# Node chunks in pairs with squares on ScalarE, a gather of destination rows in three parts, and the short moves of listed rows on windows of 43 columns

**Profile.** The page is one execution under the profiler, slowest core; times in us unless marked ns, Lnnn a source line. Parts: engine busy times, 40 slices in busy tenths (PEclk is TensorE's granted clock), DMA queues, the critical chain, the costliest instruction groups (busy, mean ns, idle before and its releaser), DMA issues. The chain is left out here.

```text
span 3722.8 us, 24704 instructions
## 1 busy us (share of the span) xinstructions
PE 586.2 (16%) x3578; PEld 352.1 (9%) x3578; DVE 2055.1 (55%) x3755; ACT 574.7 (15%) x1342; POOL 1726.4 (46%) x1741
## 2 busy tenths in 40 slices
PE   1116600001172000000002022112023323100000
PEld 0003300000062000000001001111012111000000
DVE  2006778883078554553888546106746545868552
ACT  1007701110031000000001002123212222010000
POOL 6770067777700225655546671630142343052667
PEclk7558955555586555555555555555555555555555
DMA  5000022221000111222221100110000000010000
GB/s 171 13 12 0 0 80 72 76 72 20 13 0 0 44 21 14 23 24 15 85 51 22 50 10 3 47 46 0 1 6 3 4 6 5 37 18 3 8 8 9
DMA packets 100773, 101.68 MB, mean 27 GB/s; under 512 B 58048, under 2 KB 92528, under 8 KB 98808
## 3 DMA queue, kind: packets, MB, share of 16 engines
q0 software_dynamic: 53664, 20.91, 6.0%
q1 hardware_dynamic: 47064, 80.35, 6.0%
HBM read 38.06 MB, written 60.81 MB: 27 GB/s over the span
## 5 line engine op out<-in xcount | busy, mean ns | idle before, releaser
L490 POOL DMA_INDIRECT SW<-node_table,srci x196 | 220.4, 1125 | 266.5 <-DMA node_table<-RB 203.5
L883 POOL DMA_INDIRECT out_dram<-z4w,oidx x98 | 96.5, 984 | 456.3 <-ACT oidx L2380 426.6
L481 POOL DMA_INDIRECT out_dram<-ring,ridx x196 | 206.1, 1052 | 181.4 <-DVE ridx L2120 122.6
L986 DVE TENSOR_SCALAR YW<-YW,b_d 128x784 f16<-128x784 f16 x196 | 83.0, 423 | 285.7 <-remote 240.7
L490 POOL DMA_INDIRECT XD<-in_x_dram,xdi x196 | 197.8, 1009 | 62.7 <-issue 62.7
L490 POOL DMA_INDIRECT XS<-in_x_dram,xsi x196 | 186.7, 952 | 81.6 <-issue 62.2
L2413 PE MATMUL banks<-YW 128*128 128x392 f16 x784 | 159.7, 359 | 266.4 <-issue 187.5
L465 POOL DMA_INDIRECT cring<-sums_by_list,cidx x128 | 123.9, 968 | 120.2 <-issue 79.3
L465 POOL DMA_INDIRECT cring<-sums_by_edge,cidx x56 | 53.2, 950 | 269.9 <-DVE cidx L1535 248.7
L2178 ACT ACT_TABLE_LOAD x42 | 53.9, 1283 | 667.8 <-DVEq L1041 606.5
L2495 PE MATMUL banks<-tl,dcar 128*128 128x32 f32 (+1 forms) x14 | 4.4, 404 | 830.8 <-DVEq L1334 645.6
(11 more groups left out here) (606 smaller groups left out, 3409.3 us busy)
## 6 DMA issues: line engine op xcount, KB each, us to landing
nx<-in_x_dram SPq DMA_DIRECT2D x10, 625.0 KB
YW<-in_x_dram SPq DMA_DIRECT2D x10, 625.0 KB
out_dram<-nx SPq DMA_DIRECT2D x10, 625.0 KB
out_dram<-YW SPq DMA_DIRECT2D x10, 625.0 KB
sums_by_list<-RB SPq DMA_DIRECT2D x2, 1800.0 KB
sums_by_edge<-RB SPq DMA_DIRECT2D x1, 3528.0 KB, 9.8
sums_by_list<-RB SPq DMA_DIRECT2D x2, 1600.0 KB
XS<-in_x_dram,xsi POOLq DMA_INDIRECT x196
```

Of the source, the lines that this page charges most:

```text
L481: pool.indirect_dma_start(out=table, out_offset=off, in_=ring_row(h, j, w), in_offset=None, bounds_check=limit, oob_is_err=False).then_inc ...
L490: pool.indirect_dma_start(out=dest[:, t * w:(t + 1) * w], out_offset=None, in_=table, in_offset=bass.IndirectOffsetOnAxis(ap=idx[:, t:t + ...
L883: pool.indirect_dma_start(out=out[:, :], out_offset=bass.IndirectOffsetOnAxis(ap=oidx[:, b, t:t + 1], axis=0), in_=oring[b][:, t * D:(t + ...
L986: V.tensor_scalar(oh_lo[0][:, j, :], iota_w, col(b_d), None, ALU.is_equal)
```

**Timings so far.**

| | us |
|---|---|
| median of 3 runs | 3700.73 (3690.3 to 3720.17) |
| profiled execution, own time | 3724.55 |
| profiled execution, span | 3722.8 |
| busy: VectorE / GpSimd / TensorE / ScalarE | 2055.1 / 1726.4 / 586.2 / 574.7 |
| node stage: first operation on VectorE, first one after the stage | 481.15, 844.44 |
| one 125 x 1280 operation of the node stage on VectorE | 1.49 |
| first gather of SW, first gather of XD | 476.06, 759.73 |
| first gather of list rows by GpSimd after XD, idle before it | 1263.07, 243.21 |
| idle of GpSimd before the 16 gathers of payload (from 1399.30), before the next list's (1433.38) | 56.38, 14.38 |

**Task.**

```python
x = _layernorm(x + appnp(x, src, dst))                 # 10 propagation steps
x = _layernorm(x + attention(x, src, dst, w, fc_w, ...))  # 4 heads, softmax over the edges of src
x = _layernorm(x + relational(x, src, dst, etype, ...))   # 86 relations, 16 bases
x = _layernorm(x + weighted_sum(x, src, dst, edge_weight))

def _layernorm(x, axis=-1, eps=1e-05):
    m = jnp.mean(x, axis=axis, keepdims=True)
    v = jnp.var(x, axis=axis, keepdims=True)
    return (x - m) / jnp.sqrt(v + eps)
```

**Change tried.** The node stage takes chunks in pairs, with four input buffers in place of two. The centring is one operation in place of two, and the squares go from VectorE to ScalarE, so that VectorE has seven wide operations for each chunk in place of nine. The gather of XD is cut in three: 136 columns where all 196 were, 44 after the first list's gather, 16 after the gather of the payload. In the last stage the four short shifts (8, 4, 2, 1) leave the passes over all columns; each round copies its 28 columns with the 15 ahead of them into a window and shifts there. Three semaphores become one.

```diff
+        XD_EARLY, XD_MID = 136, 180
...
-            gather_edges(pool, x[:, :], xdi, XD, D, s_xd)
+            gather_edges(pool, x[:, :], xdi, XD, D, s_xd, range(0, XD_EARLY))
...
             list_dma(pool, 0, n0, 0, 0, TW, full_d[:, :])
+            gather_edges(pool, x[:, :], xdi, XD, D, s_xd, range(XD_EARLY, XD_MID))
...
             list_dma(pool, 1, n1, 0, 0, 4, pay_d[:, :])
+            gather_edges(pool, x[:, :], xdi, XD, D, s_xd, range(XD_MID, T))
...
-            def node_chunk(n, b=0):
-
-                x3, q3, m = v3(nxs[b])[0:NODE_P], nsq3[0:NODE_P], [nr1[0:NODE_P, :]]
-                wide = lambda t: t.unsqueeze(2).to_broadcast([NODE_P, CR, D])
-                dve.wait_ge(s_nin[b], n * 16 + 16)
-                dve.sem_inc(tick, 1)
-                st.seq(V.tensor_reduce(m[0], x3, AX.X, ALU.add))
-                st.seq(V.tensor_scalar(m[0], m[0], 1.0 / D, None, ALU.mult))
-                st.seq(V.tensor_tensor(x3, x3, wide(m[0]), ALU.subtract))
-                st.seq(V.tensor_tensor(q3, x3, x3, ALU.mult))
-                st.seq(V.tensor_reduce(m[0], q3, AX.X, ALU.add))
-                root()
...
+            def node_pair(m, h):
...
+                for k in range(2):
+                    dve.wait_ge(s_nin[k], m * 32 + h * 16 + 16)
+                    dve.sem_inc(tick, 1)
+                    st.seq(V.tensor_reduce(row[k], x3[k], AX.X, ALU.add))
+                    st.seq(V.scalar_tensor_tensor(out=x3[k], in0=wide(row[k]), scalar=-1.0 / D, in1=x3[k],
+                                                  op0=ALU.mult, op1=ALU.add))
+                    dve.sem_inc(s_sqw, 1)
+                for k in range(2):
+                    squares_seen(k, 0)
+                    st.seq(V.tensor_reduce(row[k], q3[k], AX.X, ALU.add))
+                    dve.sem_inc(s_rtw, 1)
+                for k in range(2):
+                    roots_seen(k, 0)
+                    st.seq(V.reciprocal(row[k], row[k]))
+                    st.seq(V.tensor_tensor(x3[k], x3[k], wide(row[k]), ALU.mult))
+                    st.seq(V.tensor_tensor(x3[k], x3[k], mid(bc[0:NODE_P, :], CR), ALU.add))
+                    dve.sem_inc(s_sqw, 1)
...
-            with st.loop(CH // 2, 2 * NODE_STEPS) as m:
-                for b in range(2):
-                    node_chunk(m, b)
...
+            with st.loop(CH // 4, 2 * NODE_STEPS) as m:
+                with st.loop(2, NODE_STEPS) as h:
+                    node_pair(m, h)
+
+            dve.wait_ge(s_nout, 16 * CH)
...
-            listed_rows(2)
+            listed_rows(2, range(7, NEAR - 1, -1))
...
+            def expand_window(i):
+
+                first = isinstance(i, int)
+                lead = HALO if first else 0
+                rows = Y[:, 0:RC * D] if first else Y[:, bass.ds(i * (RC * D) - HALO * D, (RC + HALO) * D)]
+                st.seq(V.tensor_copy(window[:, lead:, :], rows.rearrange("p (t d) -> p t d", d=D)))
+                marks = moved[:, 0:RC] if first else moved[:, bass.ds(i * RC - HALO, RC + HALO)]
+                for b in range(NEAR):
+                    st.do(V.tensor_scalar(near_bit[b][:, lead:], marks, b, 1, ALU.logical_shift_right, ALU.bitwise_and))
+                st.wait()
+                for b in range(NEAR - 1, -1, -1):
+                    n = 1 << b
+                    dve.sem_inc(tick, 1)
+                    at_ = HALO + n if first else HALO + 1 - n
+                    width = HALO + RC - at_
+                    st.seq(V.copy_predicated(window[:, at_:, :][:, ::-1, :],
+                                             near_bit[b][:, at_:].unsqueeze(2).to_broadcast([P, width, D])[:, ::-1, :],
+                                             window[:, at_ - n:HALO + RC - n, :][:, ::-1, :]))
+                return window[:, HALO:, :]
...
-                y, sums, xs, xd = (chunk(t, i) for t in (Y, S, XS, XD))
+                sums, xs, xd = (chunk(t, i) for t in (S, XS, XD))
+                y = expand_window(i)
...
+                            A.activation(node_sq[k], node_buf(h, k), ACT.Square).then_inc(s_sqr, 1)
```

More of the change, by code:

```diff
@@ L305, in gnn_resnorm @@
         u_all = sb("u_all", [P, 2 * NH * D])
-        nsq = Y[:, 0:CR * D]
+        spare = SW[:, 4 * T:4 * T + 4 * CR * D]
+        assert 4 * T + 4 * CR * D <= CW * D
         nxs = (sb("nx", [P, CR * D])[:, :], YW[:, at + GT * P:at + GT * P + CR * D])
         assert at + GT * P + CR * D <= CW * D
-        nr1 = roots[:, 0:CR]
-        nsq3 = v3(nsq)
+        node_x = [spare[:, b * CR * D:(b + 1) * CR * D] for b in range(4)]
+        node_buf = lambda h, k: spare[0:NODE_P, bass.ds(h * (2 * CR * D) + k * (CR * D), CR * D)]
+        node_sq = (Y[0:NODE_P, 0:CR * D], nxs[1][0:NODE_P, :])
+        node_row = [bank[6 + b][0:NODE_P, 0:CR] for b in range(2)]
         dupay, drow = nxs[0][:, 0:CW * 4], nxs[0][:, CW * 4:CW * 4 + LW].bitcast(I32)
@@ L328, in gnn_resnorm @@
         s_const = sem("pool_constants_ready")
-        s_cst2 = sem("masks_ready")
-        s_ids = sem("node_indices_ready")
+        s_ids = sem("indices_digits_masks_ready")
         s_slot = sem("ring_slot_ready")
@@ L336, in gnn_resnorm @@
         s_oh, s_ohi = sem("low_onehots_ready"), sem("high_onehots_ready")
-        s_hidig, s_hfar = sem("digits_ready"), sem("high_distances_ready")
+        s_hfar = sem("high_distances_ready")
         s_ohu = sem("onehots_used")
@@ L362, in gnn_resnorm @@
         s_ri = sem("root_wanted")
-        s_nin = [sem(f"node_chunk_loaded{b}") for b in range(2)]
+        s_nin = [sem(f"node_chunk_of_pair_loaded{k}") for k in range(2)]
         s_nok = sem("node_chunk_done")
@@ L421, in gnn_resnorm @@
         s_msg, s_msgu = sem("basis_products_ready"), sem("basis_products_used")
-        NODE_STEPS = 14
+        NODE_STEPS = 2 * (2 + 1 + 3 + 1 + 2)
         ROWS_AHEAD, ROWS_BEHIND = 4, 10
-        assert CH % 2 == 0 and NG == 7 * ROUNDS == 4 * (SINGLES - 1) + 1 and SINGLES <= 2 * ROUNDS
+        XD_EARLY, XD_MID = 136, 180
+        assert CH % 4 == 0 and NG == 7 * ROUNDS == 4 * (SINGLES - 1) + 1 and SINGLES <= 2 * ROUNDS
         single_groups = [range(4 * k, min(4 * k + 4, NG)) for k in range(SINGLES)]
@@ L485, in dma_pass, with gather_edges @@
                                                     in_offset=off).then_inc(s_land[h], 16)
-        def gather_edges(pool, table, idx, dest, w, landed):
-            for t in range(T):
+        def gather_edges(pool, table, idx, dest, w, landed, columns=range(T)):
+            for t in columns:
                 pool.indirect_dma_start(out=dest[:, t * w:(t + 1) * w], out_offset=None, in_=table,
@@ L568, in node_load @@
             def node_load(c, b=0):
-                sp.dma_start(nxs[b][0:NODE_P, :], node_rows(x, c)).then_inc(s_nin[b], 16)
+                sp.dma_start(node_x[b][0:NODE_P, :], node_rows(x, c)).then_inc(s_nin[b % 2], 16)
             def node_store(c, b=0):
@@ L573, in node_store @@
                 sp.sem_inc(s_tick[4], 1)
-                sp.dma_start(node_rows(out, c), nxs[b][0:NODE_P, :]).then_inc(s_nout, 16)
+                sp.dma_start(node_rows(out, c), node_x[b][0:NODE_P, :]).then_inc(s_nout, 16)
             def node_stored(c):
@@ L584, in node_next @@
                 if n is not None:
-                    node_load(c + 2, b)
-            for b in range(2):
-                node_load(b, b)
[L589 to L593, removed]
+                    sp.wait_ge(s_nin[b % 2], c * 8 + (32 - 8 * (b % 2)))
+                    node_load(c + 4, b)
+            for b in range(4):
+                if b >= 2:
+                    sp.wait_ge(s_nin[b % 2], 16)
+                node_load(b, b)
+            with sp.Fori(0, CH // 4 - 1) as m:
+                for b in range(4):
+                    node_next(m * 4 + b, b)
+            for b in range(4):
+                node_next(CH - 4 + b, b, None)
             def fetch_moves(n, idx, dest, moved_s, landed_s, k=0, ahead_of_last=None):
@@ L970, in _ @@
             digits(srcf, a_s, b_s)
-            dve.sem_inc(s_hidig, 1)
+            dve.sem_inc(s_ids, 1)
             dve.wait_ge(s_const, 13)
@@ L977, in _ @@
             st.wait()
-            dve.sem_inc(s_cst2, 1)
+            dve.sem_inc(s_ids, 1)
             with dve.Fori(0, NG) as i:
@@ L1070, in _, with squares_seen, roots_seen @@
-            with st.loop(CH // 2, 2 * NODE_STEPS) as m:
-                for b in range(2):
-                    node_chunk(m, b)
+            wide = lambda t: t.unsqueeze(2).to_broadcast([NODE_P, CR, D])
+            def node_pair(m, h):
+                x3 = [v3(node_buf(h, k)) for k in range(2)]
+                q3 = [v3(node_sq[k]) for k in range(2)]
+                row = node_row
+                def squares_seen(k, phase):
+                    dve.wait_ge(s_sqr, m * 8 + h * 4 + (2 * phase + k + 1))
+                    dve.sem_inc(tick, 1)
+                def roots_seen(k, phase):
+                    dve.wait_ge(s_rtr, m * 8 + h * 4 + (2 * phase + k + 1))
+                    dve.sem_inc(tick, 1)
```

(61 more changed lines are left out.)

**Outcome.** Change in run time: +1.8%.

The changed kernel takes 3770.39 us (median; 3755.8 to 3798.82), the kernel before 3708.76 us beside it: ratio 1.0177, 95% interval 1.0144 to 1.0211. It is slower by 1.8%, where 2% faster was forecast. The profiled execution spans 3769.5 us (before: 3722.8).

A forecast was written before the change was run, and what follows sets the result against it. GpSimd's gather of XD was taken to bound the kernel after the node stage. Gains of 80 us (gather) and 9 (last stage), less 10 and 7 for moved gathers, gave 72 us: 3629, predicted as 3630 us, between 3580 and 3690.

The forecast's parts named there:

- The end of the gather sets the time, and the node stage's gain is off the path: After the node stage: GpSimd's gather of XD bounds; node stage ending near 735 in place of 844 us gains nothing itself.
- about 12 to 13 us: Node stage: time for each chunk with waits, down from 18 us, from seven operations of 1.49 us and two short ones.
- 60 gathers moved bring the ranking 80 us forward: Gather of XD: 60 gathers at 1.34 us each, moved behind the ranking, bring its free run 80 us forward.
- The moved gathers cost 10 and 7 us: List loops: 44 take 59 us in about 56 idle, plus 10 for slowed loops; 16 take 21 where 14 were free.
- The last stage gains 9 us: Last stage: four passes, 29 us, leave the path; first round pays 5 to 7, two slow rounds 14 together.
- two slow rounds: Last stage: two later rounds without a wait for scatters to hide the window moves pay 14 us together.
- The strongest way to a slower kernel: Moved gathers stall list loops, returning 80 us; six slow rounds cost some 17 each over 29 saved: about 3780; slower 0.07.

**Why the prediction was wrong.**

The forecast was 72 us faster (3630 us, 3580 to 3690); the kernel became 1.8% slower, 3770.39 us.

The main cause is the node stage, which the prediction had put off the path. Beside GpSimd's gather it now takes 55 to 71 us for two chunks, where it took 35.6, and it ends at 1013.6 us in place of 844.4; the ranking, which the shorter gather would have set free early (it ends at 914 us and not at 1020), then waits for the node stage and is done 20 us later than before. With the row values (sums and roots of the rows of a chunk) in SBUF again in place of PSUM, and nothing else altered, two chunks take 26.7 us, the stage ends at 759.6, the ranking at 1085.7 and the time is 3696.95 us, 0.9964 of before. With the squares on VectorE again, and nothing else altered, it is 3683.42 us, 0.9933. With the whole old node stage and the rest of the change the ratio is 0.9866 (0.9793 to 0.9939), against 1.0177 with the new one. What the fast kernels have in common is what VectorE's operations read: six wide ones for a chunk with both operands in SBUF before, four and three in the two kernels that undo half, and one in the changed kernel. Those with six, four and three hold single gathers back (means of 1125, 1212 and 1144 ns) and run without the gaps; the one with one leaves them at 980 ns, and both VectorE and ScalarE then stand for 1 to 13 us before most steps, with no recorded reason. Register addresses and the inner loop have a small part in it at most: with fixed addresses and the loop written out, slow pairs still took 49.5 to 63.0 us.

By the Trainium skill (SBUF — State Buffer, section "Who interferes with whom") a two-input VectorE instruction and a GpSimd instruction that reads SBUF exclude one another. That bears on why the gathers were held back, and the traces agree with it by the means above; the page says nothing of the slow steps.

Point by point:

- *The end of the gather sets the time, and the node stage's gain is off the path.* The first half was right for the kernel before. The step that failed is the second: "about 12 to 13 us" for a chunk, measured 28 to 36 beside the gather, so that the stage's end set the time. It was taken from operation lengths and from a stage that had run undisturbed beside the gather. The lengths were right (1.49 us each; 13.3 us a chunk with row values in SBUF). That the stage would go on running beside the gather was an assumption, though the ranking loop, of which the forecast itself said that it hardly moves there (no operation of VectorE in 40 us), was a counterexample.
- *60 gathers moved bring the ranking 80 us forward.* Right as far as the gather goes: with the old node stage the ranking ended 74 us earlier, with row values in SBUF 62. The changed kernel got none of it, as its node stage ended 100 us after its gather.
- *The moved gathers cost 10 and 7 us.* The first is mis-sized. From the end of the ranking to the end of the second list's loop 318.8 us became 376.3, and 322.5 with the gather put back whole: 54 us. From the first list's first gather to the first gather of the payload it is 180.9 us in place of 136.2, so the 44 cost 45 us and not 10; from there to the next list's gathers 40.1 in place of 34.1, so the 16 cost 6, as forecast; the second list's loop after them, put at nothing, got 7 us longer. GpSimd was idle there, as the forecast said, but VectorE's steps stood as in the node stage, 12 operations in 40 us for 63. This term alone takes most of the forecast gain from the kernels whose node stage is fast.
- *The last stage gains 9 us.* Right: 23.3 us up to the first round less 12.5 us in the rounds and the end, 10.8 us. Six rounds each got 7.3 us of moves, and 28.7 us of waits for scatters went. There are no two slow rounds now as the forecast had them: all six take 39 to 49 us where they took 32 to 62.
- *The strongest way to a slower kernel* (moved gathers stall the list loops as they stalled the ranking: 3780 us) came out near in time, 3770. Its first half did happen, with 54 us of the 80. Its second half, every round a slow one, did not, and the larger loss lay elsewhere, in the node stage.

One stretch is left over: from the second list to the last stage the changed kernel is 19.7 us faster in the profiled executions. The normalization of the tile XS alone accounts for it, 67.1 us in place of 87.2, where VectorE stood for 25 us in place of 46 before the step that needs ScalarE's roots; what held ScalarE there was not traced; smaller differences of the other parts cancel.

What stays open: which shared thing the gathers take from the other engines. The runs show that the slow steps need the gather (they end some 25 us after it: last gather to 914.4 us, last gap of over 2 us until 937.6; with the gather left whole 999.7 and 1023.6), that either half of the change in arithmetic undone removes them, and that held-back gathers go with fast node stages in every kernel traced (6 to 13 gathers of over 1.1 us among the 22 to 29 that start in 40 us, against 0 to 5 of 24 to 32 beside node stages with the gaps). They don't show the resource. In the changed kernel's last 14 us of slow steps (925 to 939 us) no gather and no DMA transfer is recorded, so neither of the two holds the engines up directly there. Nor need a gather be held back to be harmless: in the first list's loop gathers of 945 to 950 ns that come with pauses, 26 to 30 in 40 us against 32 and 33 beside the slow node stage, leave VectorE 61 to 72 operations in 40 us. How densely the gathers come may be what counts; no run varied that alone. The gather wasn't slowed by anything but VectorE, which would test the tie by itself.

**What to carry to other kernels.**

A stage that runs well beside a long series of indirect gathers without pauses may do so because its own operations hold the gathers back; moving operands to PSUM and work to another engine can take that away, and the stage can get slower by more than the operations saved. Before work is put beside such gathers, look at how the loops that already run beside them fare (idle time marked "issue"), and count what the gathers cost those loops, not only whether GpSimd is free. A gather moved into idle time of its own engine isn't free: 44 of them and 16 more cost 54 us here; on GpSimd they took 57 us, 75 with the gaps between them.

**What was unexpected of the hardware.**

- Beside gathers of 0.94 us with 0.30 us between them, VectorE and ScalarE stand 1 to 13 us before most steps, while each operation keeps its length (1.49 us for 125x1280). With a fifth to a half of the gathers stretched past 1.1 us, most of VectorE's steps follow within 0.3 to 0.4 us.
- It takes some time to set in and to end: the first pair of chunks ran at 28.1 us beside the gather, the second at 55.6; in four kernels with slow pairs the first one was fast. In the kernel before, VectorE's small steps after the node stage (837 us) ran at their usual pace beside the gather until 879 us and then stood for 26.4, 43.2 and 80.8 us, the last until 1033 us, 13 us after the gather's end. Something that fills beside the gathers and empties after them would fit; no run shows it.
- Held back, the gathers lose little: 196 of them took 237.6 us in place of 192.0, while the node stage beside them got 254 us shorter (ends at 759.6 and not at 1013.6).
